# Expert chunks of 490 slots in four tiles instead of five, and the GpSimd metadata of the next chunk ahead of the scatters

### Which function is being tuned?

```python
top_p, top_i = jax.lax.top_k(probs, TOP_K)            # TOP_K = 2 of 8 experts
w = top_p / jnp.sum(top_p, axis=-1, keepdims=True)
...
buf = buf[:-1].reshape(E, cap, Dx)                    # cap = 3920 slots for each expert
z = 2.0 * buf
z = z * jax.lax.rsqrt(jnp.mean(z * z, axis=-1, keepdims=True) + EPS)
z = z * norm_w[:, None, :]
gu = jnp.einsum('ecd,ehd->ech', z, w13)               # hidden 512, gate and up
g, u = jnp.split(gu, 2, axis=-1)
y = buf + ALPHA * jnp.einsum('ech,edh->ecd', jax.nn.silu(g) * u, w2)
y_tok = y.reshape(E * cap, Dx)[didx]
cw = (w.reshape(-1) * keep.astype(w.dtype)).astype(x.dtype)
out = (cw[:, None] * y_tok).reshape(N, TOP_K, Dx).sum(axis=1)
```

### Which lines change?

A chunk of 490 slots is split into tiles of 128, 128, 128 and 106 slots, in place of five of 98. The rows of a chunk come in two DMAs, slot by partition, the projection runs in two groups of tiles, one to a bank, and a chunk has four scatters. In GpSimd's program, the metadata of chunk c+1 now stands ahead of the scatters of chunk c. Its write of the destinations still waits until the scatters that used the same buffer, those of chunk c-1, have landed. The counts of the semaphores follow.

```diff
@@ -36,6 +36,8 @@
 CHUNK = 5 * R
 PER_EXPERT = CAP // CHUNK
 CHUNKS = EXPERTS * PER_EXPERT
+TILES = -(-CHUNK // 128)
+TILE = [min(128, CHUNK - 128 * m) for m in range(TILES)]
 ROW = E + 4
 META_N, META_SLOT, META_W = E, E + 1, E + 2
 BIG = float(1 << 20)
...
@@ -180,7 +184,7 @@
         hout = sb("hout", [R, 2, 2, E])
 
 
-        rows = sb("rows", [R, 2, 5, ROW])
+        rows = sb("rows", [128, 2, TILES, ROW])
         zT = sb("zT", [128, 2, 3, CHUNK], F16)
         w13t = sb("w13t", [128, 2, 4, 2 * HID], F16)
         w2t = sb("w2t", [128, 2, 2, 4, E], F16)
...
@@ -114,7 +116,9 @@
         base = sb("base", [R, EXPERTS])
         nreg = sb("nreg", [R, 2])
         tokid = sb("tokid", [R, 2])
-        slotid = sb("slotid", [R, 5])
+        emptyid = sb("emptyid", [R, 5])
+        slotid = sb("slotid", [128, TILES])
+        slotn = sb("slotn", [128, TILES], I32)
         empty = sb("empty", [R, 5, ROW])
...
@@ -190,11 +194,11 @@
         sg = raw[:, 0:2 * CHUNK].rearrange("p (k s) -> p k s", k=2)
         a32 = raw[:, 2 * CHUNK:4 * CHUNK].rearrange("p (k s) -> p k s", k=2)
         act = X[:, 0:8 * CHUNK].bitcast(F16).rearrange("p (c n k s) -> p c n k s", c=2, n=2, k=4)
-        yout = stream[:].rearrange("p a b -> p (a b)")[0:R, 0:10 * E].rearrange("p (c r e) -> p c r e", c=2, r=5)
-        isfirst = sb("isfirst", [R, 2, 5])
-        eq = sb("eq", [R, 3, 5])
-        desti = sb("desti", [R, 2, 5, 1], I32)
-        cw = sb("cw", [R, 2, 5])
+        yout = stream[:].rearrange("p a b -> p (a b)")[:, 0:2 * TILES * E].rearrange("p (c r e) -> p c r e", c=2, r=TILES)
+        isfirst = sb("isfirst", [128, 2, TILES])
+        eq = sb("eq", [128, 3, TILES])
+        desti = sb("desti", [128, 2, TILES, 1], I32)
+        cw = sb("cw", [128, 2, TILES])
 
 
         banks = ctx.enter_context(nc.psum_tensor("banks", [128, 8, 512], F32))
...
@@ -453,8 +457,10 @@
 
 
             def load_rows(c, pc):
-                sp.dma_start(rows[:, pc], BUF[bass.ds(c * CHUNK, CHUNK), :].rearrange("(p r) c -> p r c", p=R)
+                full = TILES - 1
+                sp.dma_start(rows[:, pc, 0:full], BUF[bass.ds(c * CHUNK, 128 * full), :].rearrange("(r p) c -> p r c", p=128)
                              ).then_inc(rows_in[pc], 16)
+                sp.dma_start(rows[0:TILE[full], pc, full], BUF[bass.ds(c * CHUNK + 128 * full, TILE[full]), :]).then_inc(rows_in[pc], 16)
 
             for p in (0, 1):
                 sp.wait_ge(scattered[p], 64 * (IMAGES // 2))
...
@@ -544,14 +550,14 @@
 
             def ft(c, pc):
 
-                wait(pe, rows_in[pc], 16 * ((c - pc) // 2 + 1) if isinstance(c, int) else c * 8 + (16 - 8 * pc))
+                wait(pe, rows_in[pc], 32 * ((c - pc) // 2 + 1) if isinstance(c, int) else c * 16 + (32 - 16 * pc))
                 if not (isinstance(c, int) and c == 0):
                     wait(pe, zt_a, c)
                     wait(pe, zt_b, c)
-                for m in range(5):
-                    r16 = rows[:, pc, m, 0:E].bitcast(F16)
+                for m, size in enumerate(TILE):
+                    r16 = rows[0:size, pc, m, 0:E].bitcast(F16)
                     for n, col in enumerate((0, 256, 128)):
-                        mm = pe.transpose(zbank[:, 512 * n + R * m:512 * n + R * m + R], r16[:, col:col + 128], id16[0:R, 0:R])
+                        mm = pe.transpose(zbank[:, 512 * n + 128 * m:512 * n + 128 * m + size], r16[:, col:col + 128], id16[0:size, 0:size])
                 mm.then_inc(ft_done, 1)
 
             def unit13(v, pc):
...
@@ -734,15 +740,15 @@
             def rows_y(c, pc, pe_):
 
                 pe.wait_ge(a_lo, 4 * c + 3)
-                for u, tiles in enumerate(((0, 1), (2, 3), (4,))):
-                    pe.wait_ge(y_ev, 3 * c + max(u - 1, 0))
+                for u, tiles in enumerate(((0, 1), (2, 3))):
+                    pe.wait_ge(y_ev, 2 * c)
                     for k in range(4):
                         if u == 0 and k == 3:
                             pe.wait_ge(a_lo, 4 * c + 4)
                         for n, m in enumerate(tiles):
-                            o = banks[0:R, 6 + (pc + u) % 2, E * n:E * n + E]
+                            o = banks[0:TILE[m], 6 + u, E * n:E * n + E]
                             for ap, wp in ((0, 0), (1, 0), (0, 1)):
-                                mm = pe.matmul(o, act[:, pc, ap, k, R * m:R * m + R], w2t[:, pe_, wp, k, :],
+                                mm = pe.matmul(o, act[:, pc, ap, k, 128 * m:128 * m + TILE[m]], w2t[:, pe_, wp, k, :],
                                                start=(n == 0 and k == 0 and ap == 0 and wp == 0),
                                                stop=(k == 3 and wp == 1), skip_group_check=True)
                     mm.then_inc(y_done, 1)
...
@@ -924,13 +930,14 @@
                     high_a(4 * c + 4, 1 - pc, 0)
 
                 if not (isinstance(c, int) and c < 2):
-                    wait(sc, y_out[pc], 40 * c - 40 * pc)
+                    wait(sc, y_out[pc], 8 * TILES * c - 8 * TILES * pc)
                 sc.wait_ge(meta_ready, 2 * (c + 1))
-                for u, tiles in enumerate(((0, 1), (2, 3), (4,))):
-                    sc.wait_ge(y_done, 3 * c + u + 1)
+                for u, tiles in enumerate(((0, 1), (2, 3))):
+                    sc.wait_ge(y_done, 2 * c + u + 1)
                     for n, m in enumerate(tiles):
-                        ev = sc.activation(yout[:, pc, m, :], banks[0:R, 6 + (pc + u) % 2, E * n:E * n + E], ACT.Copy,
-                                           scale=cw[:, pc, m:m + 1])
+                        size = TILE[m]
+                        ev = sc.activation(yout[0:size, pc, m, :], banks[0:size, 6 + u, E * n:E * n + E], ACT.Copy,
+                                           scale=cw[0:size, pc, m:m + 1])
                     ev.then_inc(y_ev, 1)
 
             over_chunks(sc, chunk)
...
@@ -1248,8 +1255,11 @@
 
             own(po.memset(empty[:], 0.0))
             own(po.iota(iotai[:, 10:15], pattern=[[1, 5]], base=0, channel_multiplier=5))
-            own(po.tensor_copy(slotid[:], iotai[:, 10:15]))
-            po.tensor_scalar(empty[:, :, META_N], slotid[:], float(N), None, ALU.add).then_inc(fill_ready, 1)
+            own(po.tensor_copy(emptyid[:], iotai[:, 10:15]))
+            po.tensor_scalar(empty[:, :, META_N], emptyid[:], float(N), None, ALU.add).then_inc(fill_ready, 1)
+            own(po.iota(slotn[:], pattern=[[128, TILES]], base=0, channel_multiplier=1))
+            own(po.tensor_copy(slotid[:], slotn[:]))
+            own(po.memset(rows[:], 0.0))
             own(po.memset(halfneg[:], -0.5))
             own(po.memset(ones32[:], 1.0))
             own(po.memset(ones16[:], 1.0))
...
@@ -1360,22 +1370,22 @@
                 own(po.tensor_tensor(eq[:, 0, :], eq[:, 1, :], rows[:, pc, :, META_W + 1], ALU.mult))
                 own(po.tensor_tensor(eq[:, 2, :], eq[:, 2, :], eq[:, 0, :], ALU.add))
                 if not (isinstance(c, int) and c < 2):
-                    wait_first(po, y_out[pc], 40 * c - 40 * pc)
+                    wait_first(po, y_out[pc], 8 * TILES * c - 8 * TILES * pc)
                 po.tensor_copy(desti[:, pc, :, 0], rows[:, pc, :, META_N]).then_inc(meta_ready, 1)
                 po.tensor_scalar(cw[:, pc, :], eq[:, 2, :], 1.0 / (W13S * W2S), None, ALU.mult).then_inc(meta_ready, 1)
 
             meta(0, 0)
 
             def chunk(c, pc, i, e, pe_, nxt, unit):
-                wait_first(po, y_ev, 3 * c + 3)
-                wait_first(po, meta_ready, 2 * (c + 1))
-
-                wait_first(po, y_out[1 - pc], 40 * (c + pc))
-                for m in range(5):
-                    po.indirect_dma_start(SUM, bass.IndirectOffsetOnAxis(ap=desti[:, pc, m, :], axis=0), yout[:, pc, m, :], None,
-                                          bounds_check=N + CHUNK - 1, oob_is_err=True, compute_op=ALU.add).then_inc(y_out[pc], 16)
                 if nxt is not None:
                     meta(c + 1, 1 - pc)
+                wait_first(po, y_ev, 2 * c + 2)
+                wait_first(po, meta_ready, 2 * (c + 1))
+
+                wait_first(po, y_out[1 - pc], 8 * TILES * (c + pc))
+                for m, size in enumerate(TILE):
+                    po.indirect_dma_start(SUM, bass.IndirectOffsetOnAxis(ap=desti[0:size, pc, m, :], axis=0), yout[0:size, pc, m, :], None,
+                                          bounds_check=N + CHUNK - 1, oob_is_err=True, compute_op=ALU.add).then_inc(y_out[pc], 16)
 
             for p in (0, 1):
                 po.wait_ge(hout_out[p], 16 * (IMAGES // 2))
```

More of the change, by code:

```diff
@@ L474, in _ @@
             for p in (0, 1):
-                sp.wait_ge(y_out[p], 80 * (CHUNKS // 2))
+                sp.wait_ge(y_out[p], 16 * TILES * (CHUNKS // 2))
             pieces = 8
```

### What does the profiler show before the change?

One profiled execution on the slowest core, in us unless ns is written; L12 is line 12 of the kernel. 1 busy time (PEld: TensorE's weight loads), 2 busy tenths in 40 slices (PEclk: granted clock), 3 DMA queues, 4 the chain that ended last, 5 costly groups with the idle time before them and its releaser, 6 DMA issues.

```text
span 3946.7 us, 114125 instructions
## 1 busy us (share of the span) xinstructions
PE 3531.4 (89%) x34976; PEld 2998.7 (76%) x34976; DVE 2914.9 (74%) x10920; ACT 2704.1 (69%) x8224; POOL 2231.8 (57%) x4063
## 2 busy tenths in 40 slices
PE   4489999999999999999999999999979999999994
PEld 2278888888888888888888888889846666666663
DVE  4469999988999999998899898989944444444431
ACT  1158888878888888887788888878735455455542
POOL 0036566665665656665566566656646666566664
PEclk8689999999999999999999999999989999999997
DMA  6682112112121111211212112111023333333334
GB/s 196 221 296 66 45 35 52 35 40 47 35 52 35 42 45 35 52 35 37 49 35 48 39 35 52 35 36 38 16 48 64 60 58 60 58 64 60 61 54 123
DMA packets 209004, 245.99 MB, mean 62 GB/s; under 512 B 37897, under 2 KB 188346, under 8 KB 204666
## 3 DMA queue, kind: packets, MB, share of 16 engines
q1 hardware_dynamic: 155258, 195.48, 17.9%
q0 software_dynamic: 53248, 43.84, 7.7%
HBM read 161.21 MB, written 87.61 MB: 63 GB/s over the span
## 4 chain that ended last, share of the span: by engine, by line
PE 35%; DVE 27%; issue 18%; POOL 11%; ACT 3%; DMA 2%; DVEq 1%; SPq 1%; POOLq 1%; ACTq 0%
POOL SUM L1375 7%; PE banks L650 7%; PE banks L606 5%; PE banks L588 4%; DVE PT L1018 4%; PE banks L542 4%; DVE L L1010 3%; DVE banks L996 3%; PE banks L745 3%; PE banks L614 3%; DVE L L1007 2%; PE banks L634 2%; PE banks L627 2%; DVE OT L1180 2%; DVE nm L996 1%
## 5 line engine op out<-in xcount | busy, mean ns | idle before, releaser
L1288 POOL TENSOR_SCALAR P<-P,rinv,nreg 98x98 f32<-98x98 f32 (+1 forms) x1536 | 806.0, 533 | 782.5 <-DVE rinv L1035 779.2
L1375 POOL DMA_INDIRECT SUM<-stream,desti x320 | 523.0, 1634 | 352.6 <-issue 337.8
L650 PE MATMUL banks<-wo,OT 128*98 128x192 f16 x6912 | 642.7, 248 | 20.3 <-DVE OT L1180 19.8
L852 ACT ACTIVATE P<-banks,nm 98x98 f32<-98x98 f32 (+1 forms) x1536 | 569.0, 376 | 132.7 <-DVE nm L996 129.1
L606 PE MATMUL banks<-XT,L 128*98 128x98 f16 (+1 forms) x7680 | 633.6, 230 | 1.9 <-DVE L L1010 1.9
L833 ACT ACTIVATE L<-xT,q 128x196 f16<-128x196 f32 x1536 | 617.7, 452 | 9.5
L650 PEld LDWEIGHTS banks<-wo,OT 128*98 128x98 f16 x6912 | 586.0, 125 | 40.4 <-DVE OT L1180 34.1
L542 PE MATMUL banks<-zT,w13t 128*128 128x490 f16 x2560 | 575.6, 372 | 19.3 <-DVE w2t L978 11.5
L588 PE MATMUL banks<-wtok,X 96*98 96x192 f32 x2048 | 546.9, 376 | 0.7 <-DVE hbuf L1079 0.7
L1200 DVE TENSOR_TENSOR raw<-banks,raw 128x490 f32<-128x490 f32 x256 | 171.2, 669 | 483.2 <-ACT raw L893 477.0
L606 PEld LDWEIGHTS banks<-XT,L 128*98 128x98 f16 x7680 | 520.0, 126 | 2.9 <-DVE L L1010 2.3
(11 more groups left out here) (194 smaller groups left out, 6576.0 us busy)
## 6 DMA issues: line engine op xcount, KB each, us to landing
X<-x SPq DMA_DIRECT2D x384, 189.0 KB, 3.9
stream<-L_attn_wte SPq DMA_DIRECT2D x28, 1344.0 KB, 8.2
BUF<-empty SPq DMA_DIRECT2D x64, 375.2 KB
rows<-BUF SPq DMA_DIRECT2D x64, 375.2 KB
SUM<-hout SPq DMA_DIRECT2D x64, 147.0 KB
out<-SUM SPq DMA_DIRECT2D x8, 1176.0 KB, 18.0
r<-L_ffn_w SPq DMA_DIRECT2D x64, 96.0 KB
SUM<-stream,desti POOLq DMA_INDIRECT x320, 3.4
```

What stands on the lines that cost most here:

```text
L650: mm = pe.matmul(o, OT[:, p, op, k, R * half:R * half + R], wo[:, wp, 3 * q + k, :], start=(q == 0 and half == 0 and k == 0 and (op, wp) = ...
L852: sc.activation(P[:, h % 4, cols], banks[0:R, h % 2, cols], ACT.Exp, bias=nm[:, h % 2, half:half + 1], scale=-1.0, accum_out=sums[:, h % 4 ...
L1288: po.tensor_scalar(P[:, h % 4, cols], P[:, h % 4, cols], rinv[:, h % 4, half:half + 1], nreg[:, half:half + 1], ALU.mult, ALU.mult).then_i ...
L1375: po.indirect_dma_start(SUM, bass.IndirectOffsetOnAxis(ap=desti[:, pc, m, :], axis=0), yout[:, pc, m, :], None, bounds_check=N + CHUNK - 1 ...
```

### How long did it take before?

| | |
|---|---|
| median of 3 runs | 3935.37 us (3930.55 to 3935.44) |
| profiled execution: its own time, its span | 3948.49 us, 3946.7 us |
| TensorE matmul, busy share of the span | 89% |
| VectorE, ScalarE, GpSimd, busy share | 74%, 69%, 57% |
| granted TensorE clock, mean | 0.967 |
| matmuls of the gate and up blocks, L542 | 2560, 575.6 us |
| matmuls of the second projection, L745 | 3840, 338.4 us |
| scatters into SUM, L1375 | 320, 523.0 us; GpSimd stood 337.8 us ahead of them in "issue" |
| chain that ended last | PE 35%, DVE 27%, issue 18%, POOL 11% |

### What happened to the run time?

New time over old: 1.0094, so slower.

The changed kernel takes 3969.72 us (median of 4 runs, 3962.79 to 3975.9) where the kernel before takes 3932.96 us (4 runs, 3929.01 to 3935.44). The ratio is 1.0094, with a 95% interval of 1.0072 to 1.0116: slower by about 37 us. The profiled executions are 3975.9 us after and 3948.49 us before.

A forecast was written before the change was run, and what follows sets the result against it. TensorE (13.5 us) or GpSimd's new ring (12.2 to 14.2 us) was to set a period of 13.5 to 14.7 us, likeliest 14.0; 1.6 us less for each of 63 chunks, 100 us, gave 3837 us (3803 to 3885).

The forecast's parts named there:

- The change acts in the stage of the experts alone: Whole kernel: only the experts' stage changes, 63 periods of 15.6 us, each shortened by 1.6 us, 100 us in all.
- mostly hidden: GpSimd's setup ahead of the attention: a few microseconds longer, with most of that not showing in the total.
- The landing of 3.4 us, taken for every scatter: Experts' stage, GpSimd: the metadata waits 3.4 us until the scatters issued just before have landed.
- a scatter of 128 rows to cost GpSimd more, 2.1 us: Experts' stage, GpSimd: each of four scatters costs 1.6 us, or 2.1 us if cost goes by rows.
- The prediction's way to a slower kernel: Experts' scatters: 128 rows cost far more, say 2.9 us; ring 17.4 us, kernel about 4050 us; chance of slower 0.03.
- The forecast's ring: Experts' stage, GpSimd: four scatters, 0.3 us between them, the landing, 1.5 us of metadata's end and preparing, 12.2 to 14.2 us.
- TensorE's 13.5: Experts' stage: TensorE's own work per chunk after the change, about 13.5 us.
- a period of 13.5 and not 14.0: Experts' stage: time per chunk after the change, 13.5 to 14.7 us, likeliest 14.0.
- GpSimd bounded the period: Experts' stage before the change: last scatter, metadata, emptied banks and TensorE's last twelve matmuls set 15.6 us a chunk.
- the 14.5 that TensorE's own work adds up to: Experts' stage before the change: four blocks of 2.23 us, 5.11 of projection, about half a microsecond more, 14.5 us.
- The new wait for the landing: Experts' stage, GpSimd: metadata overwrites destinations of scatters issued just before, so it stands until they land, 3.4 us.
- forecast 4.1: Experts' stage, TensorE: the projection falls from 60 to 48 matmuls, 4.1 us by the same pace.

### Why was the prediction wrong?

The prediction was faster by about 100 us, at 3837 us (3803 to 3885). The kernel became slower by 37 us, at 3969.7. Two steps failed, and each was large. The larger cause is the scatter of the 106-row tile, which landed after 8 us and not after 3.4: with tiles of 126 and 112 rows in its place the kernel took 116 us less, 3853.8. The other is three setup instructions of GpSimd, which made the attention stage ahead of the experts longer: with them moved behind that stage the kernel took 55 us less, 3914.8. Either repair alone made the kernel faster than the one before.

- **"The change acts in the stage of the experts alone", and the longer setup is "mostly hidden".** The three setup instructions that the change adds at the head of GpSimd's program take under 2 us once, but the attention stage behind them got 50.5 us longer (first scatter at 2969.3 instead of 2918.8 us). That is more than the 28.6 us that the experts gained. With these three instructions moved behind the attention loop, with a semaphore for the engines that need their results, and nothing else undone, the kernel took 3914.8 us, 55 less than the changed kernel and 23 less than the kernel before beside it (ratio 0.9943). With these three instructions alone added to the kernel before, it took 3985.3 us, 48 more (ratio 1.0114). That settles which part of the change it is, in both directions. How they act is less clear. In the traces a pass over two images went from 81.9 to 82.3 us, and one of the two copies of a chain of small GpSimd operations, ahead of a copy for which TensorE waits, got slower (a power 1.11 instead of 0.71 us). And the granted clock of TensorE fell to 1.2 GHz 19 times instead of 5, around idle gaps of 1.9 to 2.8 us at the loop's head that both kernels have; by the estimate from the clock record this is the larger part, about 44 us. That the longer passes bring about the falls is not shown. Addresses of tiles are not it: two unused tiles in the place of the new ones left the kernel before at 3932.9 us.
- **The landing of 3.4 us, taken for every scatter.** The prediction allowed a scatter of 128 rows to cost GpSimd more, 2.1 us, and kept the landing of 98-row scatters for all. It was the other way round. Scatters of 128 rows stayed at 1.56 us on GpSimd; the last one, of 106 rows, took 2.73 us there and landed 8.0 to 8.6 us after its start in the four chunks looked at. GpSimd goes round a ring in each chunk: the last scatter starts, it lands, the metadata is written, the next scatters start. This ring takes 15.2 us instead of the 12.2 to 14.2 forecast. Tiles of 126, 126, 126 and 112 in place of 128, 128, 128 and 106 took the kernel to 3853.8 us, 116 less than the changed kernel; 102.6 of that lies between the first and the last scatter in the traces. The prediction's way to a slower kernel was a scatter that costs more with 128 rows; the tile that costs more was the one with fewer.

A third slip hid behind these. The forecast's ring added four scatters and the landing of the last, but the landing is counted from that scatter's start, so one scatter stood in the sum twice. Without the double count its terms give 10.6 to 12.1 us, less than TensorE's 13.5, so they point to a period of 13.5 and not 14.0.

What held:

- In the kernel before, GpSimd bounded the period: the metadata followed its last scatter, and only then were the banks emptied and TensorE's last matmuls run. With the metadata moved ahead and five tiles of 98 kept, the period fell from 15.6 to 14.6 us, near the 14.5 that TensorE's own work adds up to, and the kernel to 3872.3 us (ratio 0.9851).
- The new wait for the landing was named, and it is there (219.9 us in 52 waits between 3000 and 3800 us). It cost nothing where the landing took 3.4 us, in the kernel with the new order and tiles of 98, whose period was TensorE's own.
- TensorE needs 13.5 us with 48 matmuls of projection. With the tiles of 126 and 112 the period was 13.56 us and the chain was TensorE alone. The projection's 48 matmuls took 4.12 us in the changed kernel, forecast 4.1.

How the two failures combine: 102.6 us lost to the 106-row tile and 50.5 to the attention stage. Without them the changed trace's 3973.6 us would be about 3820, in the range that was predicted. No kernel with both repaired was run; this is an estimate by a sum.

Open: whether it is the place of GpSimd's loop in its program that makes one copy of the chain slow, or something else that the three instructions change. That only the second copy is slow, pass after pass, and that it comes and goes with these instructions alone, speaks for the place; this is argued, since moving instructions changes the place and the start of the loop at once. The addresses of the tiles and a new collision with VectorE's operations are not seen to be it. Open also is why the clock falls behind one gap and not behind another of the same length.

### What carries over to other kernels?

Choose the row counts of indirect DMAs, the last tile's above all, by their divisors up to 16: by the packets counted here, 112 and 126 rows spread over 16 and 14 DMA engines, 106 rows over 2. Where a change touches one stage, compare all the others in the trace before explaining the total; setup placed ahead of a hot loop can cost more than the stage gains, and can often be placed behind it. A wait that is free at today's duration is a bet on that duration: say what happens if it doubles.

### What did the runs show of the hardware?

- A scatter of 106 rows of 768 bytes moved at 22 to 27 GB/s for most of its time, with the 16 DMA engines one to two tenths busy, and landed 8.0 to 8.6 us after its start; one of 98 rows reached 105 to 172 GB/s, with up to nine tenths busy, and landed in 3.4 us. GpSimd itself took 2.73 us for it, against 1.56 us for 128 rows; the tiny packets of 8 bytes may be why, which is not shown. Their number was in each of four traces exactly (16 - k) times rows / k for k the largest divisor up to 16: 14 for 98 rows, 18 for 126, 742 for 106, none for 112 and 128.
- The same GpSimd operation, a power over 98 x 2 elements, took 0.71 us in one copy and 1.11 us in another copy of the loop's body, in each of the kernels with three more instructions ahead of the loop (1107 to 1114 ns), and 0.71 us in both copies in the kernels without.
- Every pass of the attention loop has a gap of 1.9 to 2.8 us on TensorE at its head. For 22 of them between 400 and 2800 us the profile shows no wait that ends it, for 5 it names a GpSimd operation. The Trainium skill, "Runtime: NRT & Kernel Launch", section "Instruction fetch mechanics", states that a taken branch to a target outside the pages at hand stops the engine until a DMA has fetched it. The traces agree as far as they go: an instruction packet of 16384 bytes starts 0.3 to 1.3 us after these gaps end and another 0.3 to 0.9 us before they begin, but no run here takes the jump away.
- Behind 5 of 28 such gaps the clock fell to half in the kernel before, behind 1, 2, 5, 13, 18 and 19 in the others, and a pass with a fall took 83.6 to 88.1 us instead of 82. A pass longer by 0.3 to 0.4 us, 0.4%, went together with many falls in all four kernels that had it; which brings about which is not shown.
